# Order of TensorE's work in a row unit: both channel products first, then the low rows, the upsampling and the transform

**Trace summary.** One profiled execution on the slowest core, in us unless ns is written; L12 is line 12 of the kernel. 1 busy time (PEld: TensorE's weight loads), 2 busy tenths in 40 slices (PEclk: granted clock), 3 DMA queues, 4 the chain that ended last, 5 costly groups with the idle time before them and its releaser, 6 DMA issues.

```text
span 2199.8 us, 105776 instructions
## 1 busy us (share of the span) xinstructions
PE 1908.7 (87%) x42144; PEld 1622.4 (74%) x42144; DVE 1816.3 (83%) x1991; ACT 1478.4 (67%) x2490; POOL 1216.5 (55%) x911
## 2 busy tenths in 40 slices
PE   7999999999999878888888888888888885857774
PEld 6999999999999866666666666666666663835543
DVE  4888888888888858999999999999999995048775
ACT  3666666666666557788888887888878874036554
POOL 1222222222222238999999999999999995013221
PEclk9999999999999989999999999999999998568777
DMA  4777788878778677776767767777677778359998
GB/s 128 228 236 234 233 237 237 237 236 235 235 235 237 177 264 262 236 243 229 237 232 243 238 229 237 237 239 234 233 238 242 229 278 290 108 133 300 287 286 266
DMA packets 321816, 515.59 MB, mean 234 GB/s; under 512 B 18810, under 2 KB 220538, under 8 KB 303866
## 3 DMA queue, kind: packets, MB, share of 16 engines
q1 hardware_dynamic: 284624, 478.15, 70.1%
q10 hardware_dynamic: 37146, 36.77, 5.0%
HBM read 333.01 MB, written 179.38 MB: 233 GB/s over the span
## 4 chain that ended last, share of the span: by engine, by line
PE 48%; issue 16%; DVE 11%; DMA 8%; ACT 7%; DVEq 5%; SPq 4%; ACTq 1%; POOL 1%; POOLq 0%
PE banks L986 19%; PE banks L1000 9%; PE banks L1041 6%; PE banks L1060 6%; DVEq L826 4%; DMA out<-arena 4%; DVE arena L826 4%; PE banks L1080 4%; DVE banks L826 3%; ACT arena L666 3%; ACT rmix L640 3%; DMA arena<-x 2%; PE banks L1149 2%; SPq L471 2%; DVE arena L795 1%
## 5 line engine op out<-in xcount | busy, mean ns | idle before, releaser
L514 POOL TENSOR_TENSOR arena<-arena 128x1024 f32<-128x1024 f32 x254 | 484.1, 1906 | 84.8 <-DVE arena L858 84.8
L517 POOL TENSOR_TENSOR arena<-arena 128x1024 f32<-128x1024 f32 x254 | 494.6, 1947 | 19.9
L986 PE MATMUL banks<-arena 128*64 128x134 f32 (+1 forms) x8192 | 491.2, 277 | 8.6 <-ACT arena L593 6.2
L500 POOL TENSOR_TENSOR arena<-arena 128x518 f32<-128x518 f32 x128 | 165.4, 1292 | 559.7 <-DVE arena L795 559.7
L986 PEld LDWEIGHTS banks<-arena 128*64 128x64 f32 x8192 | 463.9, 136 | 10.0 <-issue 9.6
L795 DVE RECIPROCAL arena<-arena 128x518 f32<-128x518 f32 (+1 forms) x136 | 448.2, 3296 | 4.7
L826 DVE SCALAR_TENSOR_TENSOR banks<-arena,banks 128x512 f32<-128x512 f32 x512 | 360.2, 748 | 88.2 <-PE banks L1080 87.6
L593 ACT ACTIVATE arena<-banks 128x512 f32<-128x512 f32 x512 | 265.0, 602 | 211.0 <-PE banks L986 203.2
L1041 PE MATMUL banks<-rmix,arena 128*128 128x256 f32 x1048 | 264.2, 395 | 118.8 <-ACT rmix L640 116.7
L826 DVE SCALAR_TENSOR_TENSOR arena<-arena,banks 128x512 f32<-128x512 f32 x512 | 346.4, 718 | 0.0
L672 ACT ACTIVATE arena<-arena 128x1024 f32<-128x1024 f32 x256 | 269.1, 1051 | 93.2 <-DVE arena L826 93.0
(11 more groups left out here) (84 smaller groups left out, 1967.1 us busy)
## 6 DMA issues: line engine op xcount, KB each, us to landing
arena<-x SPq DMA_DIRECT2D x256, 1024.0 KB, 6.0
out<-arena SPq DMA_DIRECT2D x128, 510.0 KB
out<-arena SPq DMA_DIRECT2D x128, 385.5 KB, 3.5
low_scratch<-arena ACTq DMA_DIRECT2D x128, 259.0 KB, 3.1
arena<-low_scratch SPq DMA_DIRECT2D x127, 259.0 KB, 3.7
out<-arena SPq DMA_DIRECT2D x128, 129.0 KB, 7.3
arena<-w_modes SPq DMA_DIRECT2D x5, 2560.0 KB, 16.4
f_scratch<-arena SPq DMA_DIRECT2D x256, 40.0 KB
```

The lines of the kernel that those rows point to most:

```text
L514: pool.tensor_tensor(v, v, spread(rstd[s][:, 16 * g:16 * g + 16], [(1, 16), (0, C)]), ALU.mult).then_inc(vn_done, 1)
L517: pool.tensor_tensor(by_channel, by_channel, spread(lnq, [(2, C // 2), (0, 16), (1, 2)]), ALU.add).then_inc(vb_done, 1)
L986: last = pe.matmul(o[64 * e:64 * e + 64, :, 64 * m:64 * m + w], xs[s][:, m, at:at + 64], dwt_h[:, m, :, 0:w], start=(m == 0), stop=(m == C ...
```

**Starting point.**

| | before |
|---|---|
| median of 3 runs | 2198.79 us (2198.17 to 2202.03) |
| the profiled execution | 2201.55 us, span 2199.8 us |
| granted TensorE clock, 1100 to 1400 us | 1.00 |
| busy in 1100 to 1400 us: PE, DVE, ACT, POOL | 263.93, 282.74, 242.97, 281.92 us |
| the same as a share of the 300 us | 88%, 94%, 81%, 94% |
| DMA share in that stretch | 0.73 |

**Reference program.**

```python
def _L0_conv_ref(x, conv_w, conv_b, ln_w, ln_b):
    aW, dW = _dwt_last(x)
    _, u_LH = _dwt_axis(aW, -2)
    u_HL, _ = _dwt_axis(dW, -2)
    gm = jnp.sqrt(u_LH ** 2 + u_HL ** 2 + 1e-08)
    g = 1.0 / (1.0 + gm ** 2 / _K ** 2)
    u_k = x + up(g * u_LH) + up(g * u_HL)
    y = jnp.einsum('bchw,oc->bohw', u_k, conv_w) + conv_b[None, :, None, None]
    t = jnp.moveaxis(y, 1, -1)
    mu = jnp.mean(t, axis=-1, keepdims=True)
    var = jnp.mean((t - mu) ** 2, axis=-1, keepdims=True)
    t = (t - mu) / jnp.sqrt(var + _LN_EPS) * ln_w + ln_b
    return jnp.moveaxis(jax.nn.relu(t), -1, 1)

def _L1_conv_ref(x, w1):
    x_ht = dht_2d(x)
    out_ht = jnp.zeros((B, Cout, H, W), dtype=x.dtype)
    out_ht = out_ht.at[:, :, :M1, :M2].set(compl_mul2d(x_ht[:, :, :M1, :M2], w1))
    y = dht_2d(out_ht) / (H * W)
    y = gaussian_smoothing_4d(y)
    mask = (jnp.abs(freqs) <= CUTOFF).astype(y.dtype)
    return y * mask
```

**Patch.** In the loop over units on TensorE, the products of the second group move from behind the mix to ahead of it, and ahead of the three waits that the mix needs. Nothing else changes; the other engines' lists are the same.

```diff
                     products(u * 2, xt[s], 0, (xt_in[s], nth))
+                    products(u * 2 + 1, xt[s], 1)
                     if on(u, PAIRS):
                         pe.wait_ge(srow_in[s], nth)
                         pe.wait_ge(rmixed, u * 2 + PRE)
                         if on(u - LAG - 1):
                             pe.wait_ge(f_copied, u - LAG)
                         mix(srow[s], (0, 1), MIXB)
-                    products(u * 2 + 1, xt[s], 1)
                     if on(u, PAIRS):
                         upsample(u + PRE // 2, s)
                     if on(u - LAG, UNITS):
                         w_spectrum(u - LAG, 1 - s)
```

**Outcome.** The edit cost 2.2% of the run time.

The new order took 2248.57 us, the median of 4 runs (2245.45 to 2254.68), against 2200.41 us for the kernel before beside it: a ratio of 1.0216, 95% interval 1.0189 to 1.0243. It is slower by about 48 us. The profiled execution took 2250.58 us with a span of 2248.8 us, 49.0 us longer than the span before.

A forecast was written before the change was run, and what follows sets the result against it. The prediction took TensorE's list of steps, with the pause ahead of the upsample, to bound the row stage. 127 units growing 0.28 to 0.36 us add 36 to 46 us to 2199, forecast 2238 us, range 2222 to 2254.

The forecast's parts named there:

- Slower, not the same: Whole kernel: slower, 2238 us against 2199, chance 0.92; within 0.2% had 0.05 and faster 0.03.
- The rival, that VectorE at 94% busy sets the unit by itself: Row stage: VectorE sets the 8.12 us unit, the longer pause eats TensorE's waiting, time stays 2199 us; within 0.2%, chance 0.05.
- The pause ahead of the upsample becomes the whole hand-over, 1.27 to 1.35 us: TensorE between mix and upsample: drain 0.08, ScalarE's start 0.15, copying 1.06, return 0.06 us, against a 0.99 us pause before.
- Steps of 1.10, 1.10, 1.10, 1.92 and 1.86 us and this pause make 8.4 us a unit: TensorE's row-stage unit: its five steps plus the pause ahead of the upsample add to 8.4 us, against 8.12 before.
- TensorE has no slack elsewhere: Row stage: TensorE's only real pause is ahead of the upsample; its steps and that pause fill the 8.4 us unit.
- Each of 127 units grows by 0.28 to 0.36 us: Row stage: every unit lengthens by 0.28 to 0.36 us, in all 36 to 46 us.
- The earlier second products gain nothing: VectorE in the row stage: it takes the second products only after the first group's adds and channel sum; gain nothing.

**Why the prediction was right, and where its sum was right by luck.**

I had forecast 2238 us, 1.8% slower, with a range of 2222 to 2254. The kernel took 2248.57 us against 2200.41, 2.2% slower. The direction, the engine and the place of the loss were right; how the forecast growth came about was in part wrong, as follows.

The main cause of the outcome: moving the second products ahead of the mix put them, and the mix behind them, onto the way from VectorE's sums to ScalarE's copy of the mix result. That copy started 1.94 us after the sums of the unit before, limited by ScalarE's square and relu; with the new order it starts 2.46 us after them, limited by second products and mix. The whole loop (sums, copy, upsample, transform, next products, VectorE's unit) spans two units, and grew from 16.26 to 16.79 us. Over the 116 steady units that is 31.0 us of the 49 us; the first nine units of the stage lost 15.4 us and the last two 3.4 us, and these two parts are explained only in part.

What shows it: the two parts of the new order, the wait and the products, do nothing or little where only one or half of them is moved. With only the wait for VectorE's sums put ahead of the mix the kernel took 2198.77 us (ratio 0.9989, 0.9975 to 1.0002). With that wait and half of the second products ahead it took 2210.53 us (ratio 1.0040), and the copy started 1.99 us after the sums. With all ahead it is 2248.57 us and 2.46 us. And moving ScalarE's copy ahead of a relu takes 1.9% off the old order (ratio 0.9807), where the square and relu lie on the way, but nothing off the new one (it grows slower, ratio 1.0310 against 1.0216 without that move), where ScalarE waits 1.37 us for the mix instead.

Point by point:

- Slower, not the same: right. The rival, that VectorE at 94% busy sets the unit by itself, is refuted: with the copy moved ahead of the relu in the old order VectorE is busy 299.58 of 300 us and the upsamples repeat after 15.52 us instead of 16.26. Its 94% left room for 0.37 us a unit, and the new order widened that room (275.64 us busy in 300, 92%).
- "The pause ahead of the upsample becomes the whole hand-over, 1.27 to 1.35 us": the mechanism was right and the term 0.09 us or more too large. It measured 1.18 us, the same in each steady unit, where it had been 0.49 and 1.49 in turn. ScalarE starts its copies 0.05 us after the recorded end of the mix, not 0.15, and both copies take 1.08 us.
- "Steps of 1.10, 1.10, 1.10, 1.92 and 1.86 us and this pause make 8.4 us a unit": the number was hit (16.79 / 2 = 8.40), the sum was not. A unit after in which nothing but the hand-over is waited for takes 8.16 us from upsample to upsample (1172.78 to 1180.94), 0.24 less than the sum said. Besides the hand-over the products were too large in it: with nothing between them the two groups take 2.02 us from the start of the first to the mix (1176.56 to 1178.58), not 1.10 + 1.10. The other one of each pair takes 8.63, because the second products first have to wait for VectorE's sums. The prediction left this wait out, though the order puts it ahead of the mix; without it the same sum, with the measured terms, gives 8.16 - 8.13 = 0.03 us a unit, some 4 us in all (an estimate; no run has the new order without that wait). Terms that were too large stood in for a missing one, and that the sum came out is luck.
- "TensorE has no slack elsewhere": true of its list, but work is not what binds it. With 1.13 us of extra matmuls a unit in the pause, the kernel took 2247.13 us, as without.
- "Each of 127 units grows by 0.28 to 0.36 us": wrong in its evenness, and not what the steps add to. The steps and the pause make 8.35 or 8.43 us, which is 0.23 to 0.31 more than the 8.12 of before; 0.28 to 0.36 is the difference of the pauses alone. The steady units grew by 0.267, in the first range and under the second. The first nine of the stage grew by 1.7 us each, which no term foresaw. In the kernel before, seven of those nine had a pause of 0.18 us or less ahead of the upsample, so there most of the 1.18 us is new: over the nine, 10.6 us of such pauses stand against 2.4. On top of it the granted clock was lower. The windows after (us; busy PE, PEld, DVE, ACT, POOL; granted clock, DMA share, GB/s):

```profile
820.00:840.00 20.00, 14.59 (x307) 11.16 (x301) 11.39 (x15) 10.25 (x16) 13.56 (x8) 0.74 0.70 265
840.00:860.00 20.00, 16.17 (x365) 11.83 (x364) 14.58 (x20) 12.07 (x19) 14.81 (x8) 0.83 0.55 181
```

  and before:

```profile
820.00:840.00 20.00, 16.40 (x371) 12.32 (x370) 18.40 (x23) 14.76 (x23) 18.12 (x10) 0.93 0.91 337
840.00:860.00 20.00, 18.20 (x419) 13.28 (x420) 17.20 (x24) 14.39 (x23) 16.00 (x9) 0.99 0.72 238
```

  Two upsamples of the new order there, a few us behind pauses inside a group of matmuls (3.06 and 1.43 us), run at the lower of the two clock levels:

```profile
824.15 0.91 PE L1080 MATMUL banks<-arena 64*64 64x64 f32 x21 [3.06 <-issue]
824.99 2.07 PE L1030 MATMUL banks<-arena 64*66 64x64 f32 x32
828.24 3.78 PE L1041 MATMUL banks<-rmix,arena 128*128 128x256 f32 x8 [1.18 <-ACT rmix L640]
...
850.08 3.78 PE L1041 MATMUL banks<-rmix,arena 128*128 128x256 f32 x8 [1.18 <-ACT rmix L640]
```

  3.78 us against 1.99 at the higher level is a factor of 1.9. What these 15.4 us consist of stays partly open. The pauses ahead of the upsample grew by 8.2 us. Pauses of over 1 us inside a group of matmuls, with no releaser, stand in both traces between 800 and 870 us, and came to 6.2 us before and 8.3 after. By the granted clock of that stretch (0.95 before, 0.85 after) TensorE stood at the lower level for about 7 us before and 20 after; at 3.78 against 1.99 us for the same work, those 13 us more cost at most some 6 us, an estimate. With the pause ahead of the upsample filled with matmuls that share was 0.93 and nothing came back, but the pauses inside groups were longer there (11.2 us); no run isolated the clock.
- "The earlier second products gain nothing": right. VectorE takes them behind its channel sum, and no wait of it shortened.

**What to carry to other kernels.**

When work moves in one engine's list, look for the join: the place where two ways meet (here the copy, which needs both ScalarE's square and relu, and TensorE's mix). In the steady units the move cost only what it made one way longer than the other (2.46 against 1.94 us), and what was free up to 1.94 us cost one for one behind it; an engine's idle time or its busy share doesn't tell this, so follow the loop over as many units as it spans and add it up. And carry the waits of the moved work along with it: a wait that is harmless in either place alone can close a loop once its work stands ahead of something that another engine needs.

**What the runs showed of the hardware.**

The order of small matmuls within a group changes its time. The mix is made of matmuls that contract over 64 partitions, the lower half of the array for one batch image and the upper half for the other. With the halves in turn, writing banks 4 and 7 in turn, the 32 recorded matmuls took 1.18 us; with all of one half and its bank first and then all of the other, 1.94 us, 1.6 times as long, at a granted clock of 1.00. In the single records of the first, matmuls start in pairs 6 to 7 ns apart, one pair every 60 ns; in the second, one matmul starts every 60 ns, but for a few where the halves meet. The Trainium skill, in "TensorE: Matmul & The Clock Gate", Part 3 (packing small matmuls), says that matmuls in different row groups run at the same time, and in "TensorEngine Tiling (Array Packing)", Gotcha 1 (PSUM pressure), that different row tiles write to different PSUM banks. The trace agrees with the first by those starts and by the 1.18 and 1.94 us. As for the second, the mix of every kernel here writes its two halves to two banks, and no run tried it otherwise.

Of the clock, this case shows upsamples of 1.99 us at the higher level and of 3.78 us at the lower, a few us behind pauses of TensorE of up to 3.06 us. Pauses of 1.18 us alone, one in each unit of the steady part, left the granted clock at 1.00. The Trainium skill, in "TensorE: Matmul & The Clock Gate", Part 1 (the HAM clock gate), names two states of the array's clock, 1.2 and 2.4 GHz; the factor of 1.9 is near that.
